# Two-FFN mixture kernel: router logits from raw token rows, one-piece softmax, normalised rows made by GpSimd

## The edit

A second copy of x, transposed on the host, is loaded batch by batch ahead of x into `tok_t`. The router's weights are multiplied by the norm's weight and centred over the features, so that the logits are a product with the raw rows. The inverse root multiplies the logits afterwards; it is made once for all tokens. In the second FFN the raw rows are transposed on PE and copied by ScalarE. The softmax is one piece of 16 tiles. The repeated probabilities are made by three engines, and `prob_et` and the normalised rows by GpSimd. Semaphores are merged, and `tok_t` takes the place of `normed_t` in the attention block too.

```diff
+            act.dma_start(norm_col[:, :], ...).then_inc(s_router, 16)
+            act.dma_start(router_sb[:, :], router_wt).then_inc(s_router, 16)
             for b in range(BATCHES):
+                sp.dma_start(tok_t[:, b, :], x_t[:, b * SEQ:(b + 1) * SEQ]).then_inc(s_x[b], 16)
                 sp.dma_start(xres[:, tiles, :], x_tiles[:, tiles, :]).then_inc(s_x[b], 16)
...
                 # SP, each half of the rows
-                    sp.wait_ge(f["prob"], half + 1)
+                    sp.wait_ge(f["prob"], 1)
+                    sp.wait_ge(f["normed"], half + 1)
                     sp.dma_start(rows_dram[k]..., normed[:, tiles, :]).then_inc(f["rows"], 16)
...
+            def wide_and_normed(k):          # GpSimd
+                pool.wait_ge(f["prob"], 1)
+                nc.gpsimd.tensor_copy(prob_wide[:, TPB:2 * TPB, :, :], normed[:, TPB:2 * TPB, C:ROW]...)
+                nc.gpsimd.tensor_tensor(prob_et[:, :, :], expd..., tok_rec..., ALU.mult)
+                pool.wait_ge(f["root"], 1)
+                for half in range(2):
+                    for g in range(half * TILES // 2, (half + 1) * TILES // 2):
+                        ins = nc.gpsimd.tensor_scalar(normed[:, g, 0:C], xres[:, g, :], mv[:, g, 0:1],
+                                                      newton[:, 1, g:g + 1], ALU.subtract, ALU.mult)
+                    ins.then_inc(f["normed"], 1)
...
             def ffn_act(k):                  # ScalarE
-                normalise_odd(0, f["normed_act"])      # and batches 1, 2, 3
-                    nc.scalar.activation(normed_t[:, b % 2, :], bank[b % 2][:, :], ACT.Copy, scale=norm_col[:, 0:1])
-                for half in range(2):                  # Exp, then two batches of prob_wide
+                if k:
+                    for b in range(BATCHES):
+                        act.wait_ge(f["raw_ps"], b + 1)
+                        nc.scalar.activation(tok_t[:, b, :], bank[b % 2][:, :], ACT.Copy).then_inc(f["raw_t"], 1)
+                nc.scalar.activation(expd[:, :, :], logits[:, :, :], ACT.Exp).then_inc(f["exp"], 1)
+                for b in (0, 2):                       # prob_wide of batches 0 and 2
...
             # VectorE, first FFN
+            nc.vector.tensor_scalar(router_n[:, :], router_sb[:, :], norm_col[:, 0:1], None, ALU.mult)
+            for b in range(BATCHES):
+                dve.wait_ge(s_x[b], 16 * 2)
+                token_stats(b)
+                if b == 0:
+                    nc.vector.tensor_tensor(router_c[:, :], router_n[:, :], bank[0][:, 0:EXPERTS], ALU.subtract)
+            ffn_root(0)
             # VectorE, second FFN
             add_projected(1)
-            ffn_norm(1, 0)
             add_projected(2)
             add_projected(3)
-            ffn_norm(1, 1)
+            ffn_root(1)
             # softmax, for all 16 tiles at once
-                    logits[:, tiles, :] = bank[2 + half] + router_bias
+                    logits[:, :, :] = pair * newton[:, 1, :]
+                    logits[:, :, :] = logits + router_bias
+                nc.vector.tensor_copy(prob_wide[:, 3 * TPB:4 * TPB, :, :], prob_odd[:, TPB:2 * TPB, :]...)
...
             # PE
-                for half in range(2):
-                    for b in (2 * half, 2 * half + 1):
-                        pe.wait_ge(f["normed"], b + 1)
-                        pe.wait_ge(f["normed_act"], b + 1)
-                        transposes(b, f["norm_ps"])
-                    for b in (2 * half, 2 * half + 1):
-                        logit_tiles(b)
+                if k == 0:
+                    nc.tensor.matmul(bank[0][:, 0:EXPERTS], mean_of[:, :], router_n[:, :], start=True, stop=True)
+                    pe.wait_ge(s_router_c, 1)
+                    for b in range(BATCHES):
+                        logit_tiles(b)                 # waits for s_x[b] only
+                else:
+                    for half in range(2):
+                        for b in (2 * half, 2 * half + 1):
+                            pe.wait_ge(a_res, b + 1)
+                            transposes(b, xres, f["raw_ps"])
+                        for b in (2 * half, 2 * half + 1):
+                            logit_tiles(b)
```

More of the change, by code:

```diff
@@ L103, in link, with build @@
         self.wait()
-def build(nc, x, attn_w, attn_b, freq_w, freq_b, out_w, out_b, proj_w, proj_b, identity,
+def build(nc, x, x_t, attn_w, attn_b, freq_w, freq_b, out_w, out_b, proj_w, proj_b, identity,
           norm_w, router_wt, router_b, blob, fc2_b, const_f, const_i, out):
@@ L235, in build @@
         s_wts = sem("s_wts")
+        s_router = sem("s_router")
+        s_mean_of = sem("s_mean_of")
+        s_router_n = sem("s_router_n")
+        s_router_ps = sem("s_router_ps")
+        s_router_c = sem("s_router_c")
         s_zeros = sem("s_zeros")
@@ L238, in build @@
         s_expert = [sem(f"s_expert{e}") for e in range(EXPERTS)]
+        s_back = [[sem(f"s_back{par}_{b}") for b in range(BATCHES)] for par in range(2)]
+        s_taken = [sem(f"s_taken{e}") for e in range(EXPERTS)]
         s_setup = sem("s_setup")
@@ L246, in build @@
         ffn_signals = {
[L247 to L251, removed]
+            "root": "DVE: the inverse roots of all tokens",
+            "normed": "Pool: half of the tiles are normalised",
+            "raw_ps": "PE: a batch of the residual stream transposed, in PSUM",
+            "raw_t": "ACT: the same in tok_t",
             "logit": "PE: a batch's logits in PSUM",
-            "centred": "DVE: half of the tiles' logits less their maximum",
+            "centred": "DVE: the logits less their maximum",
             "exp": "ACT: their exponentials",
-            "prob": "DVE: half of the tiles' probabilities in `normed`",
-            "prob_et": "DVE: the same with experts outermost",
+            "token_rec": "DVE: one over each token's sum of them",
+            "prob": "DVE: the probabilities in `normed`",
+            "prob_et": "Pool: the same with experts outermost",
             "odd": "DVE: the probabilities that ACT compares, lowest bit set",
             "rows": "SP: token rows in DRAM",
-            "wide": "ACT: a batch's probabilities, each SEGS times",
+            "wide_act": "ACT: the probabilities of batches 0 and 2, each SEGS times",
+            "wide_pool": "Pool: those of batch 1",
+            "wide_dve": "DVE: those of batch 3",
             "cand_ps": "PE: the same transposed, in PSUM",
@@ L289, in build @@
         }
-        ffn_signals.update({f"taken{e}": "Pool: an expert's rows are gathered" for e in range(EXPERTS)})
-        ffn_signals.update({f"back{par}_{b}": "SP: a batch's sums are read back"
-                            for par in range(2) for b in range(BATCHES)})
         ffn = [{n: sem(f"s{k}_{n}") for n in ffn_signals} for k in range(2)]
@@ L481, in ffn_act @@
                 nc.scalar.preload_act_table(ACT.Exp)
-                act.wait_ge(f["shift"], 1)
-                normalise_odd(0, f["normed_act"])
[L485 to L498, removed]
@@ L504, in ffn_act @@
+                act.wait_ge(f["centred"], 1)
+                nc.scalar.activation(expd[:, :, :], logits[:, :, :], ACT.Exp).then_inc(f["exp"], 1)
+                for b in (0, 2):
+                    if b:
                         act.wait_ge(f["odd"], 1)
-                        src = prob_odd[:, :, :].bitcast(F32)
+                        src = prob_odd[:, 0:TPB, :].bitcast(F32)
                     else:
                         act.wait_ge(f["prob"], 1)
-                        src = normed[:, tiles, C:ROW]
@@ L510, in ffn_act @@
-                    for b in (2 * half, 2 * half + 1):
[L511 to L514, removed]
+                        src = normed[:, 0:TPB, C:ROW]
+                    nc.scalar.activation(
+                        prob_wide[:, b * TPB:(b + 1) * TPB, :, :],
+                        src.rearrange("p t (e a) -> p t e a", a=1)
+                        .to_broadcast([P, TPB, EXPERTS, SEGS]), ACT.Copy).then_inc(f["wide_act"], 1)
@@ L658, in normalise_even, with ffn_root, softmax @@
                     ins.then_inc(ready, 1)
[L660 to L665, removed]
+            def ffn_root(k):
+                inverse_root(slice(0, TILES), 1.0 + RMS_EPS, LN_EPS * RMS_EPS, ffn[k]["root"])
+            def softmax(k):
                 f = ffn[k]
-                tiles = half_tiles(half)
-                n = TILES // 2
@@ new lines, in by_bank @@
+                def by_bank(a):
+                    return a.rearrange("p (h t) e -> p h t e", h=2)
+                dve.wait_ge(f["root"], 1)
+                dve.wait_ge(f["logit"], BATCHES)
+                link(nc.vector.tensor_tensor(
+                    by_bank(logits[:, :, :]),
+                    pair[:, :, 0:TILES // 2 * EXPERTS].rearrange("p h (t e) -> p h t e", e=EXPERTS),
+                    newton[:, 1, :].rearrange("p (h t a) -> p h t a", h=2, a=1)
+                    .to_broadcast([P, 2, TILES // 2, EXPERTS]), ALU.mult))
```

(79 more changed lines are left out.)

84 lines of the change are left out of this document (43 added, 41 removed).

## The program it belongs to

```python
def ffn(x):                       # called with layernorm(x)
    xn = x_flat * rsqrt(mean(x_flat * x_flat) + EPS) * norm_weight
    probs = softmax(xn @ router_w.T + router_b)
    gates, idx = top_k(probs.T, cap)             # per expert, cap = 256
    xe = xn[idx]
    ye = gelu(xe @ fc1_w.T + fc1_b) @ fc2_w.T + fc2_b
    out = scatter_add(idx, ye * gates) / max(scatter_add(idx, gates), 1e-9)
x = x + 0.5 * ffn(layernorm(x))
x = x + attention(layernorm(x))
x = x + 0.5 * ffn(layernorm(x))
```

## The kernel as it stood

| what | value |
|---|---|
| time, median of 3 runs (lowest to highest) | 355.98 us (355.45 to 356.03) |
| profiled execution: its own time / its span | 355.18 us / 353.4 us |
| busy share: PE, VectorE, ScalarE, GpSimd | 63%, 61%, 46%, 27% |
| first statistics start, on the landing of batch 0 of x | 3.64 us |
| last constant (router_bias) has landed | about 8.8 us |
| granted clock, 0 to 24.9 us and 228 to 240.7 us | 1.00 |
| granted clock, 240.7 to 258 us | 0.50 |
| one inverse root for half of the tokens on VectorE (238.67 to 240.65 us) | 2.0 us |
| VectorE's statistics of one batch | 1.25 us |
| indirect gathers of the first FFN begin | 54.4 us |

### Its profile

How to read it: one execution, slowest core, us unless ns; L and a number is a source line. 1 busy time by engine, 2 the same in 40 slices (tenths; PEclk the granted TensorE clock), 3 DMA queues, 4 the chain that set the end, 5 groups by cost and what they waited for, 6 DMA issues and landing times.

```text
span 353.4 us, 5471 instructions
## 1 busy us (share of the span) xinstructions
PE 223.0 (63%) x1760; PEld 171.1 (48%) x1760; DVE 215.8 (61%) x786; ACT 164.0 (46%) x367; POOL 93.9 (27%) x91
## 2 busy tenths in 40 slices
PE   0970033999400779999999999986820218999000
PEld 0860032899300336666666666665720116998000
DVE  5747774233228918888888888899457681233053
ACT  2644402534200587887778887833555132433000
POOL 2245006778842000000000000000000027778802
PEclk9999999999955699999999999996555555999655
DMA  6999201223455000000000000000220002223484
GB/s 189 360 317 394 98 1 41 55 56 37 35 102 161 1 2 0 2 2 2 2 0 2 2 2 0 2 3 0 64 63 0 1 14 59 55 42 34 57 213 131
DMA packets 25767, 22.97 MB, mean 65 GB/s; under 512 B 3088, under 2 KB 23312, under 8 KB 25232
## 3 DMA queue, kind: packets, MB, share of 16 engines
q1 hardware_dynamic: 20432, 14.14, 12.9%
q0 software_dynamic: 5312, 8.52, 11.2%
HBM read 13.09 MB, written 9.57 MB: 64 GB/s over the span
## 4 chain that ended last, share of the span: by engine, by line
PE 41%; DVE 21%; POOL 14%; issue 10%; ACT 7%; DMA 6%; SPq 0%; DVEq 0%; POOLq 0%
POOL acc L446 9%; PE quad L1090 6%; PE bank L1146 5%; PE quad L1129 5%; PE pair L1129 5%; POOL taken L434 4%; ACT signs L520 4%; PE quad L1093 4%; PE pair L972 3%; PE quad L1042 3%; DVE stats L625 2%; DMA acc<-y_gated,token_i 2%; DVE xres L834 2%; DMA acc_sb<-acc 2%; PE bank L962 2%
## 5 line engine op out<-in xcount | busy, mean ns | idle before, releaser
L434 POOL DMA_INDIRECT taken<-rows,token_i x32 | 30.6, 955 | 205.7 <-DVE token_i L794 196.6
L446 POOL DMA_INDIRECT acc<-y_gated,token_i x32 | 45.3, 1415 | 9.8 <-issue 9.4
L544 ACT ACTIVATE hidden<-quad,weights 128x256 f32<-128x256 f32 x64 | 26.9, 471 | 41.7 <-PE quad L1042 41.3
L962 PE MATMUL bank<-cf,normed 128*128 128x128 f32 x48 | 11.0, 400 | 39.0 <-DVE normed L656 38.9
L1042 PE MATMUL quad<-taken_t,weights 128*128 128x256 f32 x128 | 34.2, 415 | 1.8 <-DVE taken_t L805 1.8
L1056 PEld LDWEIGHTS pair<-weights,hidden 128*128 128x128 f32 x256 | 30.8, 192 | 0.7
L1056 PE MATMUL pair<-weights,hidden 128*128 128x128 f32 x256 | 30.8, 275 | 0.0
L834 DVE SCALAR_TENSOR_TENSOR xres<-acc_sb,gate_sum,xres 128x128 f32<-128x128 f32 x48 | 14.5, 368 | 26.2 <-DMA acc_sb<-acc 23.2
L813 DVE TENSOR_TENSOR y_sum<-pair,fc_bias 128x256 f32<-128x256 f32 x16 | 6.8, 425 | 37.4 <-PE pair L1056 37.4
L475 ACT ACTIVATE normed<-xres,shift_by,newton 128x128 f32<-128x128 f32 x24 | 9.9, 483 | 40.2 <-DVE shift_by L649 40.2
L1042 PEld LDWEIGHTS quad<-taken_t,weights 128*128 128x128 f32 x128 | 25.3, 209 | 6.5 <-DVE taken_t L805 3.2
(11 more groups left out here) (153 smaller groups left out, 475.2 us busy)
## 6 DMA issues: line engine op xcount, KB each, us to landing
weights<-in_blob SPq DMA_DIRECT2D x8, 514.0 KB, 8.6
acc<-acc_sb POOLq DMA_DIRECT2D x4, 1024.0 KB, 8.1
acc_sb<-acc SPq DMA_DIRECT2D x16, 256.0 KB, 4.0
rows<-normed SPq DMA_DIRECT2D x4, 544.0 KB, 3.9
xres<-in_x SPq DMA_DIRECT2D x4, 256.0 KB, 3.4
out<-xres SPq DMA_DIRECT2D x4, 256.0 KB, 3.3
fc_bias<-in_fc_b SPq DMA_DIRECT2D x1, 512.0 KB, 5.9
taken<-rows,token_i POOLq DMA_INDIRECT x32, 2.5
```

Of the source, the lines that this page charges most:

```text
L434: nc.gpsimd.indirect_dma_start(out=taken[:, e, c, :], out_offset=None, in_=rows_dram[k], in_offset=bass.IndirectOffsetOnAxis(ap=token_i[:, ...
L446: nc.gpsimd.indirect_dma_start(out=acc_dram[k][e % 2], out_offset=bass.IndirectOffsetOnAxis(ap=token_i[:, n:n + 1], axis=0), in_=y_gated[: ...
L544: ins = nc.scalar.activation(hidden[:, e % 2, ft, :], quad[:, 2 * (e % 2) + half, t * CAP:(t + 1) * CAP], ACT.Gelu, bias=weights[:, e, FF ...
L962: ins = nc.tensor.transpose(bank[b % 2][:, t * P:(t + 1) * P], normed[:, b * TPB + t, 0:C], ident)
```

## A guess before measuring

Both preludes were taken to lie wholly on the path to the end. Gains of 4.5 and 3.0 us less 0.5 for GpSimd holding VectorE gave 7.0 us, so 349.0 us, range 345.3 to 352.3.

## Timing with the edit

Run time went down by 1.6%.

The changed kernel takes 350.41 us (median of 4 runs, 347.66 to 351.75), against 356.0 us (355.45 to 357.29, 4 runs) before on the same chip. The ratio is 0.9837, 95% interval 0.9808 to 0.9866: 1.6% faster, clear of noise, and within the range that was given. The profiled execution took 350.90 us, its span is 349.1 us.

What follows compares the result with a forecast made beforehand.

Steps and rivals of the forecast that it cites:

- Both preludes lie on the path to the end: Start of each FFN: nothing else runs until the first comparison, so the change is worth what these two starts gain.
- The first prelude gains 4.5 us: First FFN, before the first comparison: transposes, copies and row normalisation leave the path, ending near 20.2 us instead of 24.82.
- the router at about 5.7 us: First FFN's prelude: centred router ready at about 5.7 us, after which PE makes four batches of logits to about 13.
- The second prelude gains 3.0 us, 1.8 of them by the clock: Second FFN, projections to first comparison: 1.2 us from earlier raw transposes plus 1.8 from work at full clock.
- the term of the order: Second FFN's prelude: raw transposes start at 238.9 us instead of 241.7, ending at 257.6, a gain of only 1.2 us.
- The clock's part: Second FFN's prelude: part of the work runs at full clock in the filled idle time, saving 1 to 4 us, taken as 1.8.
- GpSimd beside the comparison rounds costs 0.5 us: Comparison rounds: GpSimd's sixteen normalisations run under them and can hold VectorE; 0.5 us taken off the gain.
- The strongest way to the other side: Normalisations hold VectorE's small steps and x_t delays constants: 8 us or more, ending near 357.5 us; chance of slower 0.03.

## Looking back

### Why the prediction was near: two opposite errors and one right cause

The main cause of the measured outcome, 350.4 us where 349.0 was forecast and 356.0 stood before, is the second FFN's prelude. There PE now transposes the raw rows in the time in which it used to wait for the inverse root, and does part of this work before its clock falls. This is worth 3.8 to 4.1 us; the first FFN's prelude, with what GpSimd's new work costs taken off, is worth 1.9. Holding these transposes back by one wait, with all else changed, gave 355.6 us, the time of before (355.4 in that set of runs); keeping the new prelude in the first FFN only gave 353.5.

- **Both preludes lie on the path to the end: right.** The stretch from the first gather to the end of the projections differs by 0.4 us between the profiles of before and after, so that what a prelude gains arrives behind it.
- **The first prelude gains 4.5 us: wrong, 2.2 us in the profile (2.2 to 2.8 in the five profiles with the same loads).** The step that failed is "the router at about 5.7 us", which means the centred router ready and PE at its logits. That time was set from the first statistics, which began at 3.64 us before, with some 2 us added for the transposed load ahead of x. The centred router was ready at 8.4 us and PE began at 8.46. Everything behind that was sized rightly: the logits took 7.0 us (forecast 7.2), and softmax, repetition and transposes another 7.1 (forecast 7.2). Two things held it: the router's weights landed at 6.94 us on ScalarE's queue, and x itself landed at about 6.7 us (read in the kernel with the router's weights loaded first). With the weights landed by 2.98 us the comparison came only 0.37 us earlier, as the centring stands on VectorE behind the statistics of the first batch. Loading three quarters less of the transposed x did not help either. The centring put ahead of the statistics, together with early weights, was not tried. In the first microseconds (2 to 4 us) the loads ran at 86 to 108 GB/s where the kernel before had 288.
- **The second prelude gains 3.0 us, 1.8 of them by the clock: right in cause, and the term of the order too small.** It gained 4.5 us in the profile (19.90 to 15.42 us from the end of the projections to the first comparison). The clock's part was sized well: with the transposes held back 3.78 us the comparison came 5.76 us later, so the clock was worth 2.0 us; by the durations alone (1.09 us instead of 1.94 for the first eight transposes, 1.95 instead of 3.58 for the first sixteen logit matmuls) it is 2.5. The order of the work gave the other 2.0 to 2.5 us, where the forecast had 1.2. That term took 11.4 us at the low clock from the end of the projections to the last logit, durations laid end to end with a wait for a copy; held back, the same work took 10.6 from its start, as the groups overlap and no copy was waited for. That the clock stayed high because the idle time was filled, as the forecast suggests, is not shown: it fell with PE busy at about 241.6 us, and with the old second prelude it outlasted 2.8 us of idle time. How long it lasts differs from one execution to the next. The Trainium skill's page "TensorE: Matmul & The Clock Gate", Part 1, says that the monitor of PE's activity that sets this clock runs freely, so that the same kernel sees the change at another moment in each run. This case agrees: the second eight transposes took 1.85, 1.16 and 1.07 us in three profiles whose code is the same there.
- **GpSimd beside the comparison rounds costs 0.5 us: right in kind, mis-sized.** It cost 1.36 us in the first FFN and 0.23 in the second; in four kernels with the same work it was 0.8 to 0.9 in the first. Leaving out 14 of the 16 normalisations brought the first FFN's rounds from 30.95 to 29.62 us, the value of before. Most of the cost, about 1.1 of 1.4 us, fell in the rounds that run beside the attention block's constants, which the normalisations had pushed back by 9 us; the forecast looked at the normalisations alone. That the displaced constants are the cause is read from steps that stand beside them in the profile; they were not moved alone. The Trainium skill's page "GPSIMD Engine Reference", Specifications, puts the contention on VectorE instructions with two SBUF inputs or in a 2-port mode. The trace agrees: two-input steps took 0.34 and 0.41 us instead of 0.15 and 0.22, while the one-input step behind them kept its 0.15.
- **The strongest way to the other side, GpSimd holding VectorE for 8 us or more: did not come.** It took each hold at 0.5 us, several in a round for four rounds of each FFN. The worst round of the changed kernel lost 0.57 us, the others at most 0.27; the worst of all kernels lost 0.67.

That 7.0 us was forecast and 5.6 measured is in part luck. The first prelude's missing 2.3 us and 1.1 us more of interference were partly offset by the second prelude's extra 1.5, which makes 5.1; the stretches that were not forecast took another 0.8, which makes the 4.3 us of the two profiles. The medians differ by 5.6 because the kernel before took 356.0 us in that set of runs; against its 355.4 and 355.0 in the later sets the gain is 5.0 to 5.4. What stays open: why the first loads are slow, and most of the 4 us between the fastest and slowest run of the changed kernel. The kernels in which the raw transposes start early spread by 1.1 to 4.1 us, and the two with that part undone or held back by 1.0; the profiles explain 1.3 us of it by the clock.

### What to carry to other kernels

Work that needs only raw data can fill an idle time of TensorE between two stages. If the full clock ends soon after, as it did here, the gain is more than the idle time, because work comes ahead of the fall: starting it 3.8 us later cost 5.8. The part of the clock varies from run to run. Making a softmax in one piece has a price beside it, as all of it then stands behind the last logit (7.1 us to the comparison instead of 4.8). When a change adds loads at the start, size the landing of the first tile anew instead of taking it from the old trace, and look at what stands behind it in the same engine's order. When work goes to an engine that was idle, look also at what that engine did there before and where it will now fall.

### What the runs showed of the hardware

Eight transposes took 1.94 us both in the first prelude at 9.17 us, where the profile's granted clock is 1.00, and in the second at 241.71 us, where it is 0.50. In the first 25 us the granted clock in these rows doesn't tell the speed at which PE works; the durations do. The same holds up to about 60 us. There the profile shows 1.00 in some kernels and 0.50 in others, which accounts for most of the difference between the mean granted clocks of before (0.850) and after (0.797). But the first expert's first eight matmuls took 3.65 us before and 3.78 after, and later ones of the same shape 1.89. Timeline and granted clock, before,

```profile
59.78 3.65 PE L1042 MATMUL quad<-taken_t,weights 128*128 128x256 f32 x8 [0.68 <-DVE taken_t L805]
60.00:65.00 5.00, 4.71 (x16) 3.58 (x17) 0.88 (x2) 1.68 (x4) 3.78 (x5) 1.00 0.24 55
```

and after:

```profile
59.03 3.78 PE L1088 MATMUL quad<-taken_t,weights 128*128 128x256 f32 x8 [0.68 <-DVE taken_t L827]
60.00:65.00 5.00, 4.85 (x16) 3.65 (x15) 0.91 (x2) 1.68 (x4) 3.78 (x5) 0.59 0.25 58
```

A mean granted clock of the whole run is therefore no measure of how fast PE worked.

The two small loads, of the norm's weight and the router's weights, took 4.6 and 5.8 us from issue to landing on ScalarE's queue beside the loads of x, and 1.9 and 1.8 us at the head of the queue of x itself. One normalisation of 128 x 128 elements on GpSimd took 0.79 us on average (32 of them, 24.9 us in all), against 0.28 us for each on VectorE before.
